# Graph network on one core: narrower edge placing in the first loop, one count sum for two, a product input in PSUM

## Chip, cores and metric

The kernel runs on one core of a Trainium2 chip. The metric is device time in microseconds. TensorE (PE; its weight loads are shown apart, as PEld), VectorE (DVE), ScalarE (ACT), GpSimd (POOL) and SyncE (SP) have a queue each; a line number such as L580 is a line of the kernel before.

## What is computed

3,125 nodes with 128 features, 53,125 directed edges sorted by destination, 8 edge types and 16 numbers on each edge. Four graph networks follow each other, each with a residual and a layer norm. The sums over edges are what costs:

```
# network 0, twice:           trans = h @ edge_W[l][type];  agg = segment_sum(trans[type, src], dst);  h = relu(gru(agg, h))
# network 1, three times:     agg = segment_sum(x W[type] / count(type, dst), dst);  h = relu(agg + x root + b)
# network 2 (graph conv.):    agg = segment_sum(x[dst] / sqrt(deg * deg), src)
# network 3:                  mean of edge_attr by src and by dst, joined to x, two dense layers
```

## The kernel before

Nodes stand in 25 blocks (`TB`) of 126 (`BS`), edges in 52 groups (`NG`) of 8 tiles (`G`) of 128. Every engine has its own program; the order between engines is set by semaphores alone, written out by hand.

**The first loop** (52 groups; 13 passes of 4, `PASSES` and `SUB`; lines 579 to 616 for PE, 966 to 986 for ACT, 1224 to 1292 for DVE, 512 to 517 for POOL, 453 to 458 for SP) does three things with each group of 1,024 edges:
1. It gathers the messages of network 0 (POOL, eight indirect DMAs into `msg`, four slots) and sums them by destination on PE (L600) with the `onehot` that DVE makes (L1228). The row numbers of a group's gathers are copied for POOL by ACT (`stage`, L964), two groups ahead (`AHEAD`); that copy stands at the head of ACT's turn for a group, behind the big copies of the group before.
2. It counts. `mark` (24 columns per tile: eight type flags, which DVE writes at L1253 over the loaded DMA data, and the 16 edge numbers) times `onehot` gives sums by destination on partitions 32 to 55 (L605), and `own`, the flags of the source's block, times the same `onehot` gives counts on partitions 64 to 88 (L608). DVE adds both to `nodes` (L1286, L1288).
3. It places each edge in a slot. PE ranks the edge within its source's block (L594, L595), DVE turns the rank into a slot's lane and column (L1259 to L1271, releasing `slot_known`) and builds `lane1h` (L1276). ACT builds `big`, for each tile a row of 500 columns that is 1 at the edge's column and 0 elsewhere: eight Abs of 500 columns (L980) and one Relu over 4,000 (L984). PE then adds `lane1h` times `big` into all 500 columns of bank 7 (`place`, L580), one group late. A block has 5 quarters (`QS`) of 512 slots, that is 4 columns each, so column = block * 20 + quarter * 4 + rank mod 4.

A matmul of float32 is two instructions in the records, so 8 tiles are 16.

**After the loop** `slots` (L1390 to L1409) reads bank 7 and makes the lists for later stages while the first GRU starts. Layers 1 to 4 each spread the node rows into `NQ` = 125 chunks of 512 slots (PE L706, ACT L1000, stored by SP to `chunks`), gather windows from them (POOL into `rec`) and sum them (PE L731, DVE L1494, and L1512 in layers 2 to 4). A run-time flag (`judge`) sends all layers to a slow general path if an assumption on the graph fails.

**The last gather stage** (networks 2 and 3): for 100 steps, POOL gathers 5 tiles into `gmsg` (four slots), DVE makes `ghot` (L1667), PE sums (L892). Beside it, 52 groups of edge numbers are summed by source: DVE makes the flag `ahi` (L1640) and multiplies it with the numbers into `aprod` by 16 instructions (L1646), ACT makes `alane`, PE sums (L899). The 52 groups stand beside the first 87 steps.

Of the kernel before, what the change touches and what calls it, by code (L numbers as in the profile page):

```python
# [14 lines left out]
I32 = mybir.dt.int32  # L15
# [36 lines left out]
NTILE = NQ * 4  # L52
CAP = QS * SPAN
# [30 lines left out]
DST_ROWS, SRC_ROWS, SB_ROWS = slice(32, 32 + TC), slice(64, 64 + A), slice(64, 64 + TB)  # L84
# [42 lines left out]
def graph_kernel(nc, xT_d, dst_rows_d, dst_d, src_d, typ_d, mark_d, w_d, b_d, iota_d, out_d):  # L127
    with ExitStack() as ctx:
# [53 lines left out]
        flags = sb("flags", [P, 5])  # L182
# [11 lines left out]
        with ExitStack() as loop_buffers:  # L194
# [3 lines left out]
            big = one("big", [P, 2, 4096])  # L198
# [12 lines left out]
            mark = one("mark", [P, SUB, G * TC])  # L211
            idx_buf = one("idx_buf", [P, SUB, G], I32)
# [11 lines left out]
        with ExitStack() as slot_buffers:  # L224
# [23 lines left out]
            with ExitStack() as gcn_buffers:  # L248
# [10 lines left out]
                ahi = three("ahi", [P, 2, G * TB])  # L259
# [26 lines left out]
        ROWS = 6144  # L286
        ZERO = 4096
# [72 lines left out]

        def feed(k):
            return x if k == 2 else h
# [17 lines left out]
        def _(eng):  # L380
# [4 lines left out]
            eng.dma_start(flat[0:NG, ROWS:ROWS + GE].bitcast(I32), dst_rows_d).then_inc(q("loaded"), 16)  # L385
# [23 lines left out]
            def layer(k):  # L409
                for i in range(NQ):  # L410
# [4 lines left out]
                    eng.dma_start(x1_d[i * P:(i + 1) * P, 0:cols], xs[:, i % XS, 0:cols])\  # L415
# [14 lines left out]
                if k == 1:  # L430
                    eng.wait_ge(q("inv_ready"), 1)
                    eng.dma_start(inv_d, acc[32:32 + T, 0:NU]).then_inc(q("inv_stored"), 16)
# [60 lines left out]
        def _(eng):  # L493
# [59 lines left out]
            for g in range(NGG):  # L553
                if g >= MSLOTS:
                    eng.wait_ge(q("gcn_sum"), g - MSLOTS + 1)
                for t in range(GT):
                    c = g * GT + t
# [5 lines left out]
        def _(eng):  # L563
# [13 lines left out]
            def first_loop():  # L577
                def place(slot):
# [3 lines left out]
                    last.then_inc(q("placed"), 1)  # L582

                eng.sem_inc(q("count_mm"), SUB)
                eng.sem_inc(q("placed"), 1)
                eng.wait_ge(q("zeros"), 1)
                mm(ps[:, 7, 0:NTILE], wt("ones"), flat[:, ZERO:ZERO + NTILE], start=True, stop=False, skip_group_check=True)
                with eng.Fori(0, PASSES) as it:
                    for s in range(SUB):
                        g = it * SUB + s  # L590
                        own = sb1h[:, s % 2, :].rearrange("p (b t) -> p b t", t=G + 1)
                        ahead = sb_seen[:, s % 2, :].rearrange("p (b t) -> p b t", t=G + 1)
                        eng.wait_ge(q("sb_known"), g + 1)
                        mm(ps[:, 4 + s % 2, 0:TB * G], wt("before"), own[:, :, 1:G + 1], start=True, stop=False)  # L594
                        mm(ps[:, 4 + s % 2, 0:TB * G], wt("ones"), ahead[:, :, 0:G], start=False, stop=True)\  # L595
                            .then_inc(q("rank_mm"), 1)
                        eng.wait_ge(q("onehot"), g + 1)
                        eng.wait_ge(q(f"gathered_{s}"), (it + 1) * (16 * G))
                        for t in range(G):
                            last = mm(ps[:, s % 2, 0:P], msg[:, s, t, :], onehot[:, s % 2, t, :], start=t == 0,  # L600
                                      stop=t == G - 1)
                        last.then_inc(q("summed"), 1)
                        eng.wait_ge(q("marked"), g + 1)
# [1177 lines left out]
```

## Time and profile before

| | us |
|---|---|
| median of 3 runs (lowest, highest) | 3360.91 (3352.05, 3370.67) |
| the profiled execution | 3351.45 |
| its span in the trace | 3349.6 |
| PE busy | 2837.0 (85%) |
| PE weight loads busy | 2312.1 (69%) |
| DVE busy | 2005.9 (60%) |
| POOL busy | 1552.7 (46%) |
| ACT busy | 1062.1 (32%) |

Busy shares are means over stages with different limits, so the table says little of any one stage; the views by stage stand below. PE's busy time counts modelled ends of pipelined matmuls; the pace of PE is read from one start to the next.

### The profile page before, as it was taken

The numbers are of one execution on the slowest core, as the hardware profiler recorded it, in microseconds if no ns is written. First come the engines' busy times: TensorE is split into PE (matmuls) and PEld (weight loads), VectorE is DVE, ScalarE is ACT, GpSimd is POOL, SyncE is SP. The second block draws the span as 40 slices with busy tenths as digits, with TensorE's granted clock in tenths as the row PEclk, the third lists the DMA queues.
The fourth block names the chain that finished last, engine by engine and source line by source line (L and its number), as shares of the span: only waits on it lengthen the run. The fifth ranks groups of instructions, "written<-read, shape, count | busy, mean of one in ns | idle before, by whom it ended". The sixth has DMA issues, their size and how long they took to land.

```text
span 3349.6 us, 49106 instructions
## 1 busy us (share of the span) xinstructions
PE 2837.0 (85%) x16338; PEld 2312.1 (69%) x16338; DVE 2005.9 (60%) x6739; ACT 1062.1 (32%) x1751; POOL 1552.7 (46%) x1641
## 2 busy tenths in 40 slices
PE   6999999997658998779987799877999876677757
PEld 2666666664658985769987799877998544444545
DVE  5665555555377866737754877534775755555524
ACT  2666766763321113430014300143001222222301
POOL 1666565630115640016630166202662777777771
PEclk9999999999879999999999999999998888888867
DMA  6211111112757651777867777677872222222221
GB/s 249 54 50 49 51 50 48 51 28 68 253 170 205 185 145 45 247 240 225 247 182 251 235 229 238 187 249 232 247 243 80 58 55 54 52 57 57 54 52 29
DMA packets 229115, 460.27 MB, mean 137 GB/s; under 512 B 40682, under 2 KB 95338, under 8 KB 228397
## 3 DMA queue, kind: packets, MB, share of 16 engines
q0 software_dynamic: 76992, 217.59, 23.7%
q1 hardware_dynamic: 151924, 240.14, 22.5%
q8 instruction: 112, 1.84, 0.2%
q14 instruction: 87, 0.70, 0.1%
HBM read 309.93 MB, written 147.65 MB: 137 GB/s over the span
## 4 chain that ended last, share of the span: by engine, by line
PE 56%; POOL 16%; DMA 15%; issue 6%; DVE 3%; ACT 3%; SPq 0%; DVEq 0%; POOLq 0%; ACTq 0%
PE ps L731 20%; POOL gmsg L495 15%; DMA chunks<-xs 14%; PE ps L580 11%; PE ps L717 5%; PE ps L706 3%; PE ps L600 3%; PE ps L605 3%; PE ps L608 2%; ACT xs L1000 2%; DMA rec<-chunks,idx 1%; PE ps L765 1%; PE ps L666 1%; POOL rec L495 1%; PE ps L750 1%
## 5 line engine op out<-in xcount | busy, mean ns | idle before, releaser
L495 POOL DMA_INDIRECT rec<-chunks,idx x596 | 584.6, 981 | 926.2 <-DMA chunks<-xs 654.5
L731 PE MATMUL ps<-dhot,rec 128*128 128x168 f32 x4768 | 701.3, 309 | 42.4 <-DMA rec<-chunks,idx 33.1
L731 PEld LDWEIGHTS ps<-dhot,rec 128*128 128x128 f32 x4768 | 693.8, 192 | 48.3 <-issue 33.5
L706 PE MATMUL ps<-hrow,shot 126*128 126x128 f32 x4000 | 514.0, 290 | 191.5 <-ACT xs L1000 155.3
L706 PEld LDWEIGHTS ps<-hrow,shot 126*128 126x128 f32 x4000 | 489.6, 203 | 215.8 <-ACT xs L1000 178.3
L495 POOL DMA_INDIRECT gmsg<-gcn_rows,gcn_idx x500 | 539.0, 1078 | 208.7 <-issue 151.5
L1494 DVE TENSOR_SCALAR dhot<-iota,dcode 128x168 f32<-128x168 f32 x2384 | 567.1, 308 | 65.2 <-PE ps L731 60.1
L495 POOL DMA_INDIRECT msg<-messages,idx_buf x416 | 398.0, 957 | 319.6 <-ACT idx_buf L964 201.9
L1479 DVE TENSOR_SCALAR shot<-srow,lane_no 126x512 f32<-126x512 uint8 x500 | 238.1, 486 | 317.4 <-PE ps L706 248.7
L1000 ACT ACTIVATE xs<-ps 128x512 f32<-128x512 f32 x500 | 287.4, 597 | 433.1 <-DMA chunks<-xs 331.6
L580 PE MATMUL ps<-big,lane1h 128*128 128x500 f32 x848 | 369.3, 589 | 0.0
L892 PE MATMUL ps<-ghot,gmsg 128*128 128x126 f32 x1000 | 169.2, 330 | 194.9 <-DMA gmsg<-gcn_rows,gcn_idx 190.6
L980 ACT ACTIVATE tmp<-iota,slot_col 128x500 f32<-128x500 f32 x416 | 256.3, 699 | 224.6 <-DVE slot_col L1271 224.6
L899 PE MATMUL ps<-aprod,alane 128*128 128x400 f32 x832 | 319.2, 541 | 2.4 <-DVE aprod L1646 2.4
L892 PEld LDWEIGHTS ps<-ghot,gmsg 128*128 128x128 f32 x1000 | 155.7, 237 | 224.1 <-issue 200.6
L580 PEld LDWEIGHTS ps<-big,lane1h 128*128 128x128 f32 x848 | 156.8, 190 | 180.1 <-issue 180.1
L899 PEld LDWEIGHTS ps<-aprod,alane 128*128 128x128 f32 x832 | 171.2, 212 | 125.1 <-issue 30.3
L1646 DVE TENSOR_TENSOR aprod<-ahi,amark 128x208 f32<-128x208 f32 x832 | 235.6, 359 | 1.8
L1009 ACT ACTIVATE acc<-ps,bias 128x252 f32<-128x252 f32 (+1 forms) x39 | 18.0, 462 | 681.7 <-PE ps L720 681.7
L1099 ACT ACTIVATE alane<-tmp,w 128x1024 f32<-128x1024 f32 x52 | 59.7, 1149 | 429.8 <-PE ps L899 429.8
L1667 DVE TENSOR_SCALAR ghot<-iota,gcn_lo 128x126 f32<-128x126 f32 x500 | 109.7, 305 | 143.3 <-PE ps L892 143.1
L984 ACT ACTIVATE big<-tmp,w 128x4000 f32<-128x4000 f32 x52 | 188.8, 3631 | 1.7
(239 smaller groups left out, 2801.2 us busy)
## 6 DMA issues: line engine op xcount, KB each, us to landing
chunks<-xs SPq DMA_DIRECT2D x375, 256.0 KB, 4.7
tmp<-inverse_counts SPq DMA_DIRECT2D x36, 1008.0 KB, 9.9
chunks<-xs SPq DMA_DIRECT2D x125, 258.0 KB, 4.5
srow<-lanes_of_slots SPq DMA_DIRECT2D x100, 320.0 KB, 4.4
messages<-big SPq DMA_DIRECT2D x25, 504.0 KB
rec<-chunks,idx POOLq DMA_INDIRECT x596, 4.0
gmsg<-gcn_rows,gcn_idx POOLq DMA_INDIRECT x500
msg<-messages,idx_buf POOLq DMA_INDIRECT x416
```

The lines of the kernel that those rows point to most:

```text
L495: eng.indirect_dma_start(buf, None, table, bass.IndirectOffsetOnAxis(ap=index, axis=0)).then_inc(sem, 16)
L580: last = mm(ps[:, 7, 0:NTILE], lane1h[:, slot, t, :], big[:, slot, t * NTILE:(t + 1) * NTILE], start=False, stop=False, skip_group_check=True)
L706: last = mm(ps[:, STAGE1_BANKS[i % 3], j * P:(j + 1) * P], shot[0:BS, i % SS, j * P:(j + 1) * P], hrow[0:BS, sb_, :], start=True, stop=True)
L731: last = mm(ps[:, 4 + i % 2, (v % 3) * WT:(v % 3 + 1) * WT], rec[:, v % RS, j * P:(j + 1) * P], dhot[:, v % DS, j * WT:(j + 1) * WT], star ...
L892: last = mm(in_chunk(ps[:, b // CB, :], b // CB, b), gmsg[:, g % MSLOTS, t, :], ghot[:, g % 3, t, :], start=c % (4 * QS) == 0, stop=c % (4 ...
L899: last = mm(ps[:, 7, 0:TB * A], alane[:, a % 2, t, :], aprod[:, a % 2, t, :], start=a == 0 and t == 0, stop=a == NG - 1 and t == G - 1)
L980: last = act(away[:, t * NTILE:(t + 1) * NTILE], iota[:, 0:NTILE], ACT.Abs, scale=-1.0, bias=slot_col[:, s, t:t + 1])
L984: act(big[:, s % 2, 0:G * NTILE], away, ACT.Relu, scale=-1.0, bias=wt("ones")[:, 0:1])\
L1000: act(xs[:, i % XS, 0:4 * P], ps[:, STAGE1_BANKS[i % 3], :], ACT.Copy).then_inc(q("x1_evac"), 1)
L1479: vec.tensor_scalar(shot[0:BS, i % SS, :], srow[0:BS, s_ % NS, (i % QS) * SPAN:(i % QS + 1) * SPAN], lane_no1[0:BS], None, ALU.is_equal).t ...
L1494: last = vec.tensor_scalar(dhot[:, v % DS, j * WT:(j + 1) * WT], iota[:, 0:WT], dcode[:, v, j:j + 1], None, ALU.is_equal)
L1646: last = vec.tensor_tensor(aprod[:, a % 2, t, b0 * A:b1 * A].rearrange("p (b a) -> p b a", a=A), hi[:, t, b0:b1].unsqueeze(2).to_broadcast ...
```

## The change

**Placing.** The 500 columns are put in another order: column = quarter * 100 + block * 4 + rank mod 4. Since edges are sorted by destination, a block's rank grows evenly with the group number, so that a group's edges lie in three neighbouring quarters. ACT and PE work on a window of 300 columns (`NEAR`), that moves: quarters 0 to 2 in passes 0 to 4, 1 to 3 in passes 5 to 7, 2 to 4 in passes 8 to 12. The loops are split for it, into three on PE and five on ACT. An edge outside its window would be lost, so placed edges are counted afterwards (`slots`) and `judge` compares with `EDGES` from two sums (the count's upper part times 16, and its lower four bits); this takes the place of the check on a block's capacity.

**Counts.** One matmul per tile with 56 columns of weights (`marks`: 25 block flags, 7 empty columns, 24 of the old `mark`) gives both counts on partitions 64 to 119, and DVE adds them with one instruction. DVE writes the block flags and the type flags into `marks`; ACT copies the 16 edge numbers from `mark` into it. `marks` has two buffers, and the loads of `mark` now wait for that copy.

**Product input.** `ahi` moves from SBUF (two buffers) to bank 6 of PSUM (one buffer).

**What follows from these.** Buffers are laid out anew at the start (`big` shrinks to 2 x 2,400, the zeroing of it waits for the table's stores, the first loops of PE and ACT wait for that). The chunks of the layers are spread by quarter first instead of by block first, and stored to the same places as before. The last stage gathers its columns through `gcn_tile` in the old order of slots.

```diff
+QCOLS = 4 * TB
+NEAR = 3 * QCOLS
+SEGMENTS = ((0, 5), (5, 8), (8, PASSES))
-DST_ROWS, SRC_ROWS, SB_ROWS = slice(32, 32 + TC), slice(64, 64 + A), slice(64, 64 + TB)
+DST_ROWS, SRC_ROWS, SB_ROWS = slice(96, 96 + TC), slice(32, 32 + A), slice(64, 64 + TB)
+TYPE_ROWS, COUNT_ROWS = slice(96, 96 + T), slice(64, 96 + TC)
+MC, MT = 32 + TC, 32
-            big = one("big", [P, 2, 4096])
+            big = one("big", [P, 2, G * NEAR])
+            marks = one("marks", [P, 2, G, MC])
+        def near_passes():
+            for at, (p0, p1) in enumerate(SEGMENTS):
+                ends_here = at < len(SEGMENTS) - 1
+                yield p0, p1 - ends_here, [at] * SUB
+                if ends_here:
+                    yield p1 - 1, p1, [at] * (SUB - 1) + [at + 1]
+        def gcn_tile(n):
+            r = n % (4 * QS)
+            return r // 4 * QCOLS + n // (4 * QS) * 4 + r % 4
...
# SyncE, loads of mark
-                    eng.wait_ge(q("count_mm"), it * SUB + s + 1)
+                    eng.wait_ge(q("attr_kept"), it * SUB + s + 1)
# SyncE, layer: where a chunk is stored
-                    eng.dma_start(x1_d[i * P:(i + 1) * P, 0:cols], xs[:, i % XS, 0:cols])\
+                    at = (i % TB * QS + i // TB) * P
+                    eng.dma_start(x1_d[at:at + P, 0:cols], xs[:, i % XS, 0:cols])\
...
# TensorE, first loop (one of three loops)
-                        last = mm(ps[:, 7, 0:NTILE], lane1h[:, slot, t, :], big[:, slot, t * NTILE:(t + 1) * NTILE],
+                        last = mm(ps[:, 7, at * QCOLS:at * QCOLS + NEAR], lane1h[:, slot, t, :],
+                                  big[:, slot, t * NEAR:(t + 1) * NEAR],
                                   start=False, stop=False, skip_group_check=True)
-                        for t in range(G):
-                            mm(ps[DST_ROWS, 2 + s % 2, 0:P], mark[:, s, t * TC:(t + 1) * TC], onehot[:, s % 2, t, :],
-                               start=t == 0, stop=t == G - 1)
-                        for t in range(G):
-                            last = mm(ps[SB_ROWS, 2 + s % 2, 0:P], own[:, :, t + 1], onehot[:, s % 2, t, :],
-                                      start=t == 0, stop=t == G - 1)
+                            eng.wait_ge(q("attr_kept"), g + 1 + SUB)
+                            for t in range(G):
+                                last = mm(ps[COUNT_ROWS, 2 + s % 2, 0:P], marks[:, s % 2, t, :], onehot[:, s % 2, t, :],
+                                          start=t == 0, stop=t == G - 1)
...
# ScalarE, first loop (one of five loops)
+                            eng.wait_ge(q(f"mark_loaded_{s}"), (it + 1) * 16)
+                            eng.wait_ge(q("count_mm"), g + (SUB - 1))
+                            act(marks[:, s % 2, :, MT + T:], by_group(mark[:, s, :], TC)[:, :, T:], ACT.Copy)\
+                                .then_inc(q("attr_kept"), 1)
                             eng.wait_ge(q("slot_known"), g + 1)
                             eng.wait_ge(q("tile_ready"), g + 1)
                             for t in range(G):
-                            last = act(away[:, t * NTILE:(t + 1) * NTILE], iota[:, 0:NTILE], ACT.Abs, scale=-1.0,
+                                last = act(away[:, t * NEAR:(t + 1) * NEAR], iota[:, ats[s] * QCOLS:ats[s] * QCOLS + NEAR], ACT.Abs, scale=-1.0,
                                            bias=slot_col[:, s, t:t + 1])
...
-                        act(big[:, s % 2, 0:G * NTILE], away, ACT.Relu, scale=-1.0, bias=wt("ones")[:, 0:1])\
+                            act(big[:, s % 2, :], away, ACT.Relu, scale=-1.0, bias=wt("ones")[:, 0:1])\
# VectorE, first loop
-                        eng.wait_ge(q(f"mark_loaded_{s}"), (it + 1) * 16)
-                        vec.tensor_tensor(by_group(mark[:, s, :], TC)[:, :, 0:T],
+                        vec.tensor_tensor(marks[:, s % 2, :, 0:TB], over_lanes(iota[:, 0:TB], G), over_tiles(src_sb[:, tiles], TB),
+                                          ALU.is_equal)
+                        vec.tensor_tensor(marks[:, s % 2, :, MT:MT + T],
...
-                        st.did(vec.tensor_tensor(nodes[DST_ROWS, ds(base, P)], ... ps[DST_ROWS, 2 + s % 2, 0:P], ALU.add))
-                        vec.tensor_tensor(nodes[SB_ROWS, ds(base, P)], ... ps[SB_ROWS, 2 + s % 2, 0:P], ALU.add)
+                        vec.tensor_tensor(nodes[COUNT_ROWS, ds(base, P)], ... ps[COUNT_ROWS, 2 + s % 2, 0:P], ALU.add)
# VectorE, slots
+                st.did(vec.tensor_scalar(none_f, src1_i, 0.0, None, ALU.is_gt))
                 vec.tensor_copy(src1[:], src1_i).then_inc(q("src1_ready"), 1)
...
+                st.do(vec.tensor_reduce(ok_f[:], none_f, AX.X, ALU.add))
+                st.do(vec.tensor_copy(placed_i[:, 0:1], ok_f[:]))
+                st.did(vec.tensor_scalar(placed_i[:, 1:2], placed_i[:, 0:1], 4, None, ALU.arith_shift_right))
+                st.did(vec.tensor_scalar(placed_i[:, 2:3], placed_i[:, 0:1], 15, None, ALU.bitwise_and))
+                st.settle()
+                st.did(vec.tensor_copy(flags[:, 4:6], placed_i[:, 1:3]))
...
# VectorE, last gather stage
             def attr(a):
                 if a >= 2:
                     eng.wait_ge(q("attr_mm"), a - 1)
-                hi = by_group(ahi[:, a % 2, :], TB)
+                if a >= 1:
+                    eng.wait_ge(q("attr_prod"), a)
+                hi = by_group(ps[:, 6, P:P + G * TB], TB)
```

## Rows read from the trace of the kernel before

**Rows 1.** Stretches (start:end, length, busy us (xcount) per engine, clock, DMA).

```profile
101.00:740.00 639.00, 639.00 (x3464) 434.05 (x3463) 377.48 (x1627) 439.84 (x508) 374.75 (x392) 1.00 0.18 48
...
2586.00:3190.00 604.00, 447.81 (x1769) 304.12 (x1769) 355.40 (x1341) 171.96 (x442) 472.55 (x430) 0.87 0.24 55
3190.00:3278.00 88.00, 50.15 (x219) 37.91 (x217) 18.23 (x68) 0.00 (x0) 66.49 (x71) 0.65 0.23 52
```

**Rows 2.** Waits, 100 to 740 us: who waited for whom, us, times, longest.

```profile
ACT tmp L980 <- DVE slot_col L1271: 197.5, 51, 3.9
...
POOL msg L495 <- ACT idx_buf L964: 133.5, 49, 6.1
```

**Rows 3.** Timeline of one loop group: start, us, what, [idle before].

```profile
512.94 6.97 PE L580 MATMUL ps<-big,lane1h 128*128 128x500 f32 x16
...
514.16 0.37 DVE L1246 TENSOR_TENSOR sb1h<-iota,src_sb 128x200 f32<-128x200 f32 x1
...
515.01 3.63 ACT L984 ACTIVATE big<-tmp,w 128x4000 f32<-128x4000 f32 x1
515.11 1.67 DVE L1228 TENSOR_SCALAR onehot<-iota,dst_lo 128x128 f32<-128x128 f32 x8
...
519.75 0.50 PE L594 MATMUL ps<-sb1h,w 128*128 128x200 f32 x2
...
520.43 1.95 PE L600 MATMUL ps<-onehot,msg 128*128 128x128 f32 x16
...
522.31 1.60 PE L605 MATMUL ps<-onehot,mark 128*24 128x128 f32 x13
...
522.53 2.14 DVE L1276 TENSOR_SCALAR lane1h<-iota,slot_lane,payload 128x128 f32<-128x128 f32 x8
...
525.52 0.69 PE L580 MATMUL ps<-big,lane1h 128*128 128x500 f32 x1
```

**Rows 4.** Groups by line, whole span.

```profile
L495 POOL DMA_INDIRECT msg<-messages,idx_buf x416 | 398.0, 957 | 319.6 <-ACT idx_buf L964 201.9 <-issue 117.8
...
L980 ACT ACTIVATE tmp<-iota,slot_col 128x500 f32<-128x500 f32 x416 | 256.3, 699 | 224.6 <-DVE slot_col L1271 224.6
...
L984 ACT ACTIVATE big<-tmp,w 128x4000 f32<-128x4000 f32 x52 | 188.8, 3631 | 1.7
...
L1483 DVE TENSOR_REDUCE deg_part<-shot 126x1 f32<-126x512 f32 x125 | 85.8, 686 | 4.3
...
L1268 DVE CAST slot_lane<-rank_i 128x8 f32<-128x8 int32 x52 | 9.1, 175 | 1.8
```

**Rows 5.** Timeline of GpSimd, loop start.

```profile
98.05 0.95 POOL L495 DMA_INDIRECT msg<-messages,idx_buf  x1 [0.30 <-issue]
105.15 0.95 POOL L495 DMA_INDIRECT msg<-messages,idx_buf  x1 [6.15 <-ACT idx_buf L964]
```

**Rows 6.** Timeline, end of the loop.

```profile
739.38 13.68 PE L580 MATMUL ps<-big,lane1h 128*128 128x500 f32 x32
...
753.10 0.68 DVE L1393 CAST agg_rows<-ps 128x500 int32<-128x500 f32 x1 [12.90 <-PE ps L580]
```

**Rows 7.** Tile gmsg: count, duration ns min/median/max, first and last start.

```profile
L495 POOL DMA_INDIRECT gmsg<-gcn_rows,gcn_idx x500: 943/947/3575, 2586.3 to 3276.9; - x167
```

**Rows 8.** The chain of waits, end of the last stage.

```profile
3276.89 4.95 DMA gmsg<-gcn_rows,gcn_idx
```

**Rows 9.** Timeline, products of the last stage beside a gather.

```profile
2898.48 4.52 DVE L1646 TENSOR_TENSOR aprod<-ahi,amark 128x208 f32<-128x208 f32 x16
...
2900.25 3.57 POOL L495 DMA_INDIRECT gmsg<-gcn_rows,gcn_idx  x1 [0.30 <-issue]
```

**Rows 10.** Timeline, window sums of a layer.

```profile
1561.43 1.02 POOL L495 DMA_INDIRECT rec<-chunks,idx  x1 [0.30 <-PE ps L731]
1562.46 0.68 DVE L1512 TENSOR_TENSOR agg_rows<-ps,tmp 128x504 f32<-128x504 f32 x1 [0.19 <-PE ps L731]
1562.75 0.95 POOL L495 DMA_INDIRECT rec<-chunks,idx  x1 [0.30 <-issue]
```

More of the change, by code:

```diff
@@ L582, in place @@
                     last.then_inc(q("placed"), 1)
+                eng.wait_ge(q("zeros"), 1)
                 eng.sem_inc(q("count_mm"), SUB)
                 eng.sem_inc(q("placed"), 1)
[L586 to L598, printed above, removed]
-                        for t in range(G):
[L600 to L603, printed above, removed]
-                        for t in range(G):
-                            mm(ps[DST_ROWS, 2 + s % 2, 0:P], mark[:, s, t * TC:(t + 1) * TC], onehot[:, s % 2, t, :],
-                               start=t == 0, stop=t == G - 1)
-                        for t in range(G):
-                            last = mm(ps[SB_ROWS, 2 + s % 2, 0:P], own[:, :, t + 1], onehot[:, s % 2, t, :],
-                                      start=t == 0, stop=t == G - 1)
-                        last.then_inc(q("count_mm"), 1)
-                        eng.wait_ge(q("tile_ready"), g + 1)
-                        eng.wait_ge(q("lane_ready"), g + 1)
-                        place((s + 1) % 2)
@@ new lines, in first_loop @@
+                mm(ps[:, 7, 0:NTILE], wt("ones"), lanes_flat[:, GE:GE + NTILE], start=True, stop=False, skip_group_check=True)
+                for at, (p0, p1) in enumerate(SEGMENTS):
+                    with eng.Fori(p0, p1) as it:
+                        for s in range(SUB):
+                            g = it * SUB + s
+                            own = sb1h[:, s % 2, :].rearrange("p (b t) -> p b t", t=G + 1)
+                            ahead = sb_seen[:, s % 2, :].rearrange("p (b t) -> p b t", t=G + 1)
+                            eng.wait_ge(q("sb_known"), g + 1)
+                            mm(ps[:, 4 + s % 2, 0:TB * G], wt("before"), own[:, :, 1:G + 1], start=True, stop=False)
+                            mm(ps[:, 4 + s % 2, 0:TB * G], wt("ones"), ahead[:, :, 0:G], start=False, stop=True)\
+                                .then_inc(q("rank_mm"), 1)
+                            eng.wait_ge(q("onehot"), g + 1)
+                            eng.wait_ge(q(f"gathered_{s}"), (it + 1) * (16 * G))
+                            for t in range(G):
+                                last = mm(ps[:, s % 2, 0:P], msg[:, s, t, :], onehot[:, s % 2, t, :], start=t == 0,
+                                          stop=t == G - 1)
+                            last.then_inc(q("summed"), 1)
+                            eng.wait_ge(q("marked"), g + 1)
+                            eng.wait_ge(q("attr_kept"), g + 1 + SUB)
+                            for t in range(G):
+                                last = mm(ps[COUNT_ROWS, 2 + s % 2, 0:P], marks[:, s % 2, t, :], onehot[:, s % 2, t, :],
+                                          start=t == 0, stop=t == G - 1)
+                            last.then_inc(q("count_mm"), 1)
+                            eng.wait_ge(q("tile_ready"), g + 1)
+                            eng.wait_ge(q("lane_ready"), g + 1)
+                            place((s + 1) % 2, at)
@@ L860, in _ @@
             for b in range(TB):
-                last = mm(ps[0:BS, 3, b:b + 1], block_of(nodes, b)[32:32 + T], wt("ones")[32:32 + T, 0:1], start=True,
+                last = mm(ps[0:BS, 3, b:b + 1], block_of(nodes, b)[TYPE_ROWS], wt("ones")[TYPE_ROWS, 0:1], start=True,
                           stop=True)
@@ L1236, in first_loop @@
                 with eng.Fori(0, PASSES) as it:
[L1237 removed]
+                    st.enter(it, 10 * SUB)
                     for s in range(SUB):
```

97 lines of the change are left out of this document (50 added, 47 removed).

## Prediction

> **What bounds the kernel now.** I read the stretches first, then the waits, then the timeline inside each stage that the change touches.
>
> Two stages are touched in their pace. In the first loop PE is busy for the whole of its 639 us, at a granted clock of 1.00, the upper level of 2.4 GHz [rows 1]; ACT waits for DVE, and POOL for the row numbers that ACT copies [rows 2]. One group shows why. Placement starts at 512.94 and the next at 525.52, so a group takes 12.58 us, and between them PE goes from one item to the next without a pause: 6.81 us placing (to 519.75), 0.68 ranking, 1.88 summing (520.43 to 522.31), 3.21 for both counts [rows 3]. The loop is PE's own work.
>
> In the last gather stage PE is busy 448 of 604 us, DVE 355, at a clock of 0.87, while POOL issues gathers from 2586.3 to 3276.9 [rows 1, 7]. That is 690.6 us for 499 steps, 1.384 us each, and POOL's pause between two is 0.30 where nothing holds it [rows 5, 9]; with the median of 0.947 a step would be 1.25 us. This stage is POOL's: the chain at its end is the last gather landing, 4.95 us after its issue began [rows 8].
>
> **The first loop, part by part.**
>
> *Placing.* 16 instructions of 500 columns took 6.81 us, 0.4256 each; four of 200 took 0.68, 0.170 each. So a column costs 0.852 ns and 300 columns 0.255 us; 16 of them take 4.09.
>
> *Counts.* 32 instructions of 128 columns behind 24 or 25 weight columns took 3.21 us, 0.100 each; 16 behind 128 weight columns took 1.88, 0.1175 each [rows 3]. The merged ones have 56 weight columns, so 16 take 1.60 to 1.88; I take 1.73, between them. PE per group: 4.09 + 0.68 + 1.88 + 1.73 = 8.38 us, 4.20 less.
>
> *ACT.* 639 us hold 50.8 groups, so it works 439.84 / 50.8 = 8.66 us per group [rows 1]. A column costs (3631 - 699) / 3500 = 0.838 ns [rows 4]. Abs loses 8 x 200 columns and Relu 1600, 1.34 us each; the new copy of 128 columns is 0.699 less 372 columns, 0.39 us. New: 6.4 us.
>
> *DVE.* 377.48 / 50.8 = 7.43 us per group, plus one comparison of 200 columns (0.37, as L1246 [rows 3]), less one small add. At most 7.8 us.
>
> *POOL.* Eight gathers, each 0.947 to 0.957 and a pause of 0.30 [rows 4, 5, 7]: 10.0 to 10.06 us. It was covered by PE's 12.58. With PE at 8.38, nothing covers it: POOL is late next, and a third of what PE saves is worth nothing. Two things may lengthen it. A gather beside a burst of DVE tensor_scalar took 1.02 us, 0.07 more [rows 10]; the loop's bursts are 1.67 + 2.14 us [rows 3], some three of eight gathers, 0.21. The two comparisons with both inputs in SBUF may cost up to 0.1 each. So 10.0 to 10.4, and I take 10.15, because the loop's own mean of 0.957 holds such events already.
>
> *Can the others keep to 10.15?* The new waits are these. ACT's copy stands ahead of its wait for slot_known, and needs a `mark` load and the count two groups back; queued behind it are Abs, Relu and then the next group's row numbers. Take the sum of group g to start when its gathers land, 3.7 us after the end of POOL's turn. Sum, count and placement end 7.7 us later, ranking 0.7 later, DVE's rank steps about 2, ACT's Abs and Relu about 6: together 20, and then the row numbers for three groups on can be staged. Three turns of POOL are 30 us. The wait costs nothing; if ACT were over 10 us it would. The loads of `mark` wait for ACT's copy instead of the count; they are four groups ahead.
>
> *The sum of the loop.* POOL's 24th gather started at 98.05, and then it waited until 105.15 for row numbers that stand behind the first Abs and Relu [rows 5]. ACT's turn is 2.68 shorter and 0.39 longer, so this becomes 102.9. From there 49 groups x 10.15 = 497.4, to 600.3. The last gather begins 1.25 earlier and lands 4.95 later, 604.0; then 1.88 + 1.73 + two placements of 4.09 = 615.8. Before, the last placements end at 739.38 + 13.68 = 753.06 [rows 6]. Saving: 137 us (125 at 10.4, 144.6 at 10.0).
>
> **Loop edges.** Three loops on PE and five on ACT instead of one each: no row shows the price of a restart. ACT has 3.7 us spare per group and PE 1.8, so I take 3 us for all, between 0 and 10. Zeroing moves between buffers of about the same size while PE and DVE are still at the state products: nothing, and 2 us if it isn't covered.
>
> **`slots`.** DVE starts at once at the loop's end [rows 6] and the GRU waits for it. New: a comparison of 500 columns (at most the 0.68 of L1393), a sum over 500 (0.69, as 512 in L1483), and four small ones of 0.175 [rows 4, 6]: 2.07; part may stand beside PE's products, so 1 to 2.1. I take 2. The additions to `judge` stand in a layer where DVE waits for stores: nothing, else 1.
>
> **The last gather stage.** While DVE's 16 products run (4.52 us), a gather took 3.57 us instead of 0.95 [rows 9]. Against that, in a layer DVE's L1512 reads one input in PSUM and one in SBUF, and the gather that starts inside its 0.68 us took 0.95 [rows 10]. The change gives L1646 just this pair of inputs. All that may come back is 690.6 - 499 x 1.25 = 66.8 us. I keep 12 back: 5 for the 52 instructions of L1640, whose inputs stay in SBUF, and 7 for the tensor_scalar bursts and for the first steps, where PE rather than POOL may be late. Gain 55, between 0 and 66. DVE is not the next bound: even if each product with a PSUM input took 0.4 us, 16 make 6.4 per edge group, against 1.69 steps x 5 x 1.25 = 10.6 us of POOL. The single buffer is waited for only by DVE itself, after its own products.
>
> By the Trainium skill, page "SBUF — State Buffer", section "Who interferes with whom", an instruction of DVE with at most one input in SBUF and outside the two-port modes doesn't contend with GpSimd, and one with two such inputs contends where GpSimd reads. The trace agrees, 3.57 against 0.95 us; by the rule the gain would be close to the 66.8.
>
> **Layers.** Spreading by quarter moves as many bytes, from and to the same places. PE wants all node rows by its 24th chunk instead of its 120th, but ACT queues all the copies of rows ahead of its first chunk. Nothing.
>
> **Sum.** 3351.45 (the profiled execution) - 137 - 55 + 3 + 2 = 3164. The median of the runs shown is 9.5 us above that execution, whose time is below all three; I go half way and say 3168.
>
> **Rivals.**
>
> A. *The product's move gives nothing*, since POOL is held up by something else in DVE's burst, or the steps are then set by PE. For: PE has work for 72 to 74% of that stage at a clock of 0.87. Against: the pair of rows above, and PE waits rather than POOL. Time: 3168 + 55 = 3223.
>
> B. *PE stays the loop's bound because its clock falls.* It will wait some 1.8 of 10.15 us for gathers, where before it never did. In stretches in which it waited for gathers the clock was 0.87 with 74% busy and 0.65 with 57% busy [rows 1], so partly at the lower level of 1.2 GHz. At 0.87 a group would be 9.6 us and POOL still decides; at 0.65, 12.9 us, and the loop is (12.9 - 10.15) x 49 = 135 us longer: 3303. It decides from a mean clock below 8.38 / 10.15 = 0.83. Against: with 8.38 of 10.15 us of work at full clock the loop is fuller than either stretch, and as PE slows it is busy all the time, where the clock was 1.00.
>
> C. *Slower: DVE shuts POOL out in the loop.* If each gather had to wait out every burst that it meets, a group would take POOL 10.0 + 1.67 + 2.14 + 2 x 0.37 = 14.55 us. The loop would end at 831, 78 us later, and with the 55 of the last stage the time is 3384. It decides from 13.97 us per group; between 13.6 and 14.3 nothing would be measured. Against: the gather beside the burst in rows 10 took 0.07 more, and the loop's mean is 0.957. For: POOL has so far waited for ACT in this loop, so that its phase against DVE was always the same; now it slides.
>
> The same section of that page says of the two-port modes, which copies and tensor_scalar can enter, that the engine that issues first holds the pair for the whole instruction and the other fully blocks. By this rule C's bursts would count in full. The trace doesn't bear that out, with 1.02 against 0.95 us.
>
> D. *The change doesn't do what it says:* an edge falls outside its window, the count is short of 53125, and all layers take the general path: 52 x 25 steps of at least 1.88 us, 2.4 ms, five times over, so above 15 ms. Against: a block of sources gets 2125 edges over 52 groups, 40.9 a group. A window of 300 columns holds 1536 ranks; at the first change (group 20, about rank 800, needed 512) and at the second (group 32, about 1290, needed 1024) the margin is over 250, and the ranks that end a window (1536 and 2048) are over 700 away.
>
> **How the numbers follow.** The forecast has 0.79 and its own range is 3143 to 3190 (loop at 10.0 to 10.4, product at 66 to 45, edges 0 to 10, and the 9.5 us between execution and median). A has 0.12, B 0.05, C 0.03, D 0.01. The range reaches from 3143 to A's 3225 and leaves out B, C, D and a little at the ends. Half a per cent, 17 us, is about what a measurement of this kernel can tell from no change. Faster: forecast, A, B, 0.96. No change: 0.01, out of C near its point of decision. Slower: 0.02 of C and D, 0.03.
>
> **What would show it.** In the changed trace: place instructions 0.255 us apart; PE per group waiting 1 to 2 us for the DMA of `msg` ahead of its sums; POOL without a wait for ACT after its first three groups, at 10.0 to 10.4 us a group; the last placement ending near 616; gathers beside L1646 at 0.95 with none above 2 us, and the stage's gathers over 630 to 645 us. The prediction is wrong if POOL still waits for ACT in the loop, if the gathers' mean there goes above 1.05, or if the median of `gmsg` stays and its mean too.

## The result: 51.66 ms, because 76 edges fall outside their windows

The changed kernel takes 51659.94 us (median of 10 runs, 51638.84 to 51682.73) against 3362.74 us (10 runs, 3349.71 to 3381.62) before: a ratio of 15.361, 95% interval 15.327 to 15.396. That is rival D of the prediction, which had a chance of 0.01.

The page of the kernel after: its span, the rows of tenths of TensorE and of its clock over 40 slices, and four of its costliest groups.

```profile
span 51660.8 us, 408630 instructions
...
PE   7555555654444444544444445444444465555555
...
PEclk9666666666666666766666667666666676666666
...
L664 PE MATMUL ps<-gen_1h,gen_msg 128*128 128x128 f32 x104000 | 22814.1, 408 | 25141.9 <-DVE gen_1h L1384 16719.0
...
L1391 DVE TENSOR_TENSOR acc<-acc,ps 128x128 f32 x6500 | 1868.5, 287 | 25219.1 <-PE ps L664 25219.1
L1384 DVE TENSOR_SCALAR gen_1h<-iota,gen_lo,gen_w 128x128 f32<-128x128 f32 x31200 | 8349.1, 344 | 172.0
L1387 DVE TENSOR_SCALAR gen_1h<-iota,gen_lo 128x128 f32<-128x128 f32 x20800 | 4311.0, 282 | 93.3
```

The buffers that begin with `gen_` belong to the general path. Its sum L1391 ran 6500 times, which is 5 layers x 52 groups x 25 blocks: all five layers took it. The tile `bad_flag` shows when that was decided (in each row the count, the duration as min/median/max in ns, the first and the last start in us):

```profile
L393 POOLq TENSOR_LOAD <-bad_flag x5: 288/296/299, 1116.6 to 42753.8; - x5
...
L1482 DVE CAST bad_flag<-bad_f x1: 143/143/143, 775.5 to 775.5; 128x1 int32<-128x1 f32 x1
```

At 775.5 us `judge` had found the count of placed edges below 53125, and each layer reads the flag afterwards. One layer's steps in the timeline of the kernel after (start, us, engine and instruction, idle before):

```profile
1555.63 1.66 DVE L1387 TENSOR_SCALAR gen_1h<-iota,gen_lo 128x128 f32<-128x128 f32 x8
...
1557.34 3.78 PE L664 MATMUL ps<-gen_1h,gen_msg 128*128 128x128 f32 x16 [2.80 <-DVE gen_1h L1387]
1561.28 0.29 DVE L1391 TENSOR_TENSOR acc<-acc,ps 128x128 f32 x1 [3.99 <-PE ps L664]
1562.01 0.17 DVE L1379 SCALAR_TENSOR_TENSOR gen_lo<-iota,gen_key 128x8 f32 x1 [0.45 <-DVE acc L1391]
```

DVE and PE take turns: DVE writes the selections and waits 3.99 us for PE, PE works and waits 2.80 for DVE. Against the same kernel with its windows mended (3186.5 us, below) a step costs (51660.8 - 3186.5) / 6500 = 7.46 us on average; of that 6.58 us are the step itself here (from one L1387 to the next, at 1555.63 and 1562.21), and the rest is what lies between groups and between layers, and the longer steps of the three layers that use L1384.

What the blind sum was about lies ahead of the flag and can be read all the same. The stretches of the kernel after, in the columns of [rows 1]: the first loop, and a thousand microseconds of the general path.

```profile
101.00:600.00 499.00, 434.89 (x2578) 358.05 (x2576) 371.31 (x1586) 306.89 (x548) 380.05 (x389) 1.00 0.23 60
...
1500.00:2500.00 1000.00, 522.26 (x2368) 481.71 (x2368) 312.69 (x1480) 0.00 (x0) 47.32 (x60) 0.61 0.01 3
```

PE, busy for 639 of 639 us before, is now busy for 434.89 of 499, still at a granted clock of 1.00. The waits of that stretch, where [rows 2] had POOL waiting 133.5 us for ACT:

```profile
POOL msg L514 <- issue: 116.7, 383, 0.3
PE ps L621 <- DMA msg<-messages,idx_buf: 64.1, 45, 1.9
...
POOL msg L514 <- ACT idx_buf L982: 3.9, 6, 2.3
```

POOL has nothing to wait for but the pause between two of its own gathers, and PE waits for what POOL gathers. One group in the timeline, where [rows 3] had 12.58 us of PE without a gap:

```profile
300.24 1.95 PE L627 MATMUL ps<-onehot,marks 128*56 128x128 f32 x16
...
302.13 4.31 PE L599 MATMUL ps<-big,lane1h 128*128 128x300 f32 x16
...
303.11 0.94 POOL L514 DMA_INDIRECT msg<-messages,idx_buf  x1 [0.30 <-issue]
304.17 1.68 DVE L1251 TENSOR_SCALAR onehot<-iota,dst_lo 128x128 f32<-128x128 f32 x8
304.36 0.94 POOL L514 DMA_INDIRECT msg<-messages,idx_buf  x1 [0.30 <-issue]
...
306.27 0.50 PE L615 MATMUL ps<-sb1h,w 128*128 128x200 f32 x2
306.61 0.50 PE L616 MATMUL ps<-sb_seen,w 128*128 128x200 f32 x2
...
308.29 0.91 PE L621 MATMUL ps<-onehot,msg 128*128 128x128 f32 x6 [1.18 <-DMA msg<-messages,idx_buf]
```

The end of the loop, which answers to [rows 6], and the tile `gmsg`, which answers to [rows 7]. The layers between them took the general path, so that only the count, durations and the length of the stage compare: 42767.8 - 42137.8 = 630.0 us, with a longest gather of 1.32 us.

```profile
612.50 8.35 PE L599 MATMUL ps<-big,lane1h 128*128 128x300 f32 x32
...
620.88 0.68 DVE L1415 CAST agg_rows<-ps 128x500 int32<-128x500 f32 x1 [7.87 <-PE ps L599]
```

```profile
L514 POOL DMA_INDIRECT gmsg<-gcn_rows,gcn_idx x500: 940/944/1319, 42137.8 to 42767.8; - x167
```

### The profile page after: what moved, and what is told of

It is laid out like the page before. It is cut to its first block, busy times and chain, and to the rows that moved or that the text cites. A ratio compares the mean times of both kernels' runs of the same rounds, so it can differ in the third digit from the quotient of the medians.

```text
span 51660.8 us, 408630 instructions
## 1 busy us (share of the span) xinstructions
PE 25848.3 (50%) x120752; PEld 23526.0 (46%) x120752; DVE 17812.9 (34%) x72400; ACT 994.7 (2%) x1903; POOL 4727.1 (9%) x5489
## 3 DMA queue, kind: packets, MB, share of 16 engines
q8 instruction: 115, 1.88, 0.0%
## 4 chain that ended last, share of the span: by engine, by line
PE 48%; DVE 29%; issue 11%; POOL 7%; DVEq 4%; DMA 2%; ACT 0%; POOLq 0%; SPq 0%; ACTq 0%
PE ps L664 44%; DVE gen_1h L1384 15%; DVE gen_1h L1387 8%; DVE acc L1391 4%; POOL gen_msg L514 3%; DVE gen_lo L1379 2%; DVEq L1374 2%; POOL gen_w L514 2%; PE ps L750 1%; DMA chunks<-xs 1%; POOL gmsg L514 1%; DVEq L1391 1%; DMA gen_w<-inverse_counts,gen_stage 1%; DVEq L1379 1%; POOL msg L514 1%
## 5 line engine op out<-in xcount | busy, mean ns | idle before, releaser
L664 PE MATMUL ps<-gen_1h,gen_msg 128*128 128x128 f32 x104000 | 22814.1, 408 | 25141.9 <-DVE gen_1h L1384 16719.0
L664 PEld LDWEIGHTS ps<-gen_1h,gen_msg 128*128 128x128 f32 x104000 | 21003.4, 308 | 26954.7 <-DVE gen_1h L1384 17818.0
L1391 DVE TENSOR_TENSOR acc<-acc,ps 128x128 f32 x6500 | 1868.5, 287 | 25219.1 <-PE ps L664 25219.1
L1384 DVE TENSOR_SCALAR gen_1h<-iota,gen_lo,gen_w 128x128 f32<-128x128 f32 x31200 | 8349.1, 344 | 172.0
L1387 DVE TENSOR_SCALAR gen_1h<-iota,gen_lo 128x128 f32<-128x128 f32 x20800 | 4311.0, 282 | 93.3
L1379 DVE SCALAR_TENSOR_TENSOR gen_lo<-iota,gen_key 128x8 f32 x6500 | 1084.7, 167 | 6845.1 <-DMA gen_w<-inverse_counts,gen_stage 3595.2
L514 POOL DMA_INDIRECT gen_msg<-messages,gen_stage x1664 | 1574.4, 946 | 656.5 <-issue 493.0
L514 POOL DMA_INDIRECT gen_w<-inverse_counts,gen_stage x1248 | 1177.4, 943 | 380.3 <-issue 380.3
L514 POOL DMA_INDIRECT gen_msg<-gcn_rows,gen_stage x416 | 393.8, 947 | 160.9 <-issue 120.1
```

The costliest lines, as they stand in the source:

```text
L514: eng.indirect_dma_start(buf, None, table, bass.IndirectOffsetOnAxis(ap=index, axis=0)).then_inc(sem, 16)
L664: last = mm(ps[:, 0, 0:P], gen_msg[:, t, :], gen_1h[:, t, :], start=t == 0, stop=t == G - 1)
L1379: gst.do(vec.scalar_tensor_tensor(out=gen_lo[:], in0=iota[:, ds(b, 1)].to_broadcast([P, G]), scalar=-float(P), in1=gen_key[:, tiles], op0= ...
L1384: last = vec.tensor_scalar(gen_1h[:, t, :], iota[:, 0:P], gen_lo[:, t:t + 1], gen_w[:, t:t + 1], ALU.is_equal, ALU.mult)
L1387: last = vec.tensor_scalar(gen_1h[:, t, :], iota[:, 0:P], gen_lo[:, t:t + 1], None, ALU.is_equal)
L1391: gst.do(vec.tensor_tensor(acc[:, block_b], acc[:, block_b], ps[:, 0, 0:P], ALU.add))
```

## Experiments

**1. Which edges are lost.** The graph is an input, so the ranks can be counted from it. Blocks 0 to 23 hold 126 source nodes each, the last 3125 - 24 x 126 = 101. Its 1692 edges reach 948 ahead of group 31, 982 ahead of group 32, 1018 ahead of group 33. The window that passes 8 to 12 use holds ranks from 1024 on. With four groups to a pass, and the step taken in the last group of the pass before (`near_passes` in the diff), the window moves at group 31, one group ahead of the 32 that the prediction reckoned with. So 34 edges of group 31, 36 of group 32 and 6 of group 33 have ranks below 1024: 76, all of block 24. Counted in the same way, with the step one pass later (group 35) no edge is lost: the block is then at 1082, 58 ranks clear. A threshold lowered by just as many tells this count from any other cause of the flag.

```diff
# need_53049, need_53050: the windows as changed, another threshold in judge
-vec.tensor_scalar(bad_code[:], ok_f[:], float(EDGES), None, ALU.is_lt)
+vec.tensor_scalar(bad_code[:], ok_f[:], float(EDGES - 76), None, ALU.is_lt)   # need_53049
+vec.tensor_scalar(bad_code[:], ok_f[:], float(EDGES - 75), None, ALU.is_lt)   # need_53050
# window_at_9
-SEGMENTS = ((0, 5), (5, 8), (8, PASSES))
+SEGMENTS = ((0, 5), (5, 9), (9, PASSES))
```

> The changed kernel with its windows as they are, judged against 53,049 edges instead of 53,125; the sums it computes lack the edges that were not placed. Counted from the input, the windows miss 76 edges, all with sources in the last block, in groups 31 to 33, so 53,049 are placed. Theory W: the count suffices, the fast path is taken, 3150 to 3175 us. Rival J: 51,660 us, unless the count were wrong by no more than 76.

> As the last, but judged against 53,050 edges, one more. Theory W: one edge short, so the general path and about 51,660 us. Rival J, with a count that is wrong by some other amount: the same time as with 53,049, whichever that is.

> The changed kernel with the second change of window one pass later: passes 0 to 4, 5 to 8, 9 to 12. Theory W (the fallback ran because edges of the last block of sources, which has only 101 nodes and so gets about 31 edges a group instead of 41, had ranks under 1024 when the third window began): no edge is lost, the general path is not taken, and the time is what the stages of the changed kernel's own trace add up to, 3351 - 132 (loop ends at 621 instead of 753) - 62 (gathers of the last stage at 0.950 instead of 1.078) + 3, so 3150 to 3175 us. Rival J (the new count of placed edges or the judgement on it is itself at fault, whatever is placed): 51,660 us again. Rival O (another of the flags is raised): 51,660 us again.

Measured, one run each: 3190.67 us with the threshold at 53049, and 51630.57 us at 53050. One unit of the threshold moves the time by 48 ms, so exactly 53049 edges are placed. The pages' first lines:

```profile
span 3188.9 us, 47623 instructions
```

```profile
span 51628.8 us, 408630 instructions
```

With the second step at pass 9 the time is 3186.85 us (5 runs, 3182.13 to 3188.95) against 3360.73: ratio 0.9482, interval 0.9461 to 0.9502. The windows are the whole cause, and the rest of the change is worth 5%. The expectations for `need_53049` and `window_at_9` had 3150 to 3175 us, so both came out 12 to 16 us above their range; experiment 5 is about that.

**2. A window of 400.** If POOL sets the pace of the loop, PE has time to spare, and a wider window with one step costs nothing while it clears the margin at both ends.

```diff
-NEAR = 3 * QCOLS
-SEGMENTS = ((0, 5), (5, 8), (8, PASSES))
+NEAR = 4 * QCOLS
+SEGMENTS = ((0, 8), (8, PASSES))
```

> The changed kernel with windows of 400 of 500 columns and one change of window, after pass 7 (quarters 0 to 3, then 1 to 4). Theory W: no block of sources can be out of it by less than 400 ranks, so the fallback is not taken. Theory G (the loop is now POOL's, at 10.26 us a group): PE per group 8.58 + 16 x 0.085 = 9.94 us and ACT 7.7, both still under POOL, so the time equals that of the 300-column kernel with the later change within 8 us. Rival P (PE and its waits set the loop): 1.36 us x 52 = 71 us longer. Rival J: 51,660 us.

Measured: 3177.26 us (3174.34 to 3185.05), ratio 0.9465, interval 0.9443 to 0.9487. It beats the kernel before, and it isn't slower than `window_at_9`, from which its interval doesn't tell it apart. Its median is 9.6 us lower although its loop ends later; the traces have that difference behind the loop, in stages that the windows don't touch (window sums of 1510.5 against 1525.2 us). The first loop of `window_at_9` and of this kernel, as stretches:

```profile
101.00:600.00 499.00, 436.63 (x2586) 359.48 (x2585) 371.31 (x1589) 308.50 (x551) 379.40 (x390) 1.00 0.23 61
```

```profile
101.00:600.00 499.00, 495.37 (x2582) 360.07 (x2581) 370.03 (x1583) 371.76 (x544) 377.98 (x388) 1.00 0.23 60
```

The 100 columns fill PE's idle time, 436.63 to 495.37 us, and POOL issues 388 gathers instead of 390. The last placing instruction starts at 622.8 instead of 617.9.

**3. Whose is the loop now?** Two kernels separate POOL from PE. One gives PE about 1.8 us more per group and POOL nothing; the other leaves out two of POOL's eight gathers per group (the messages of two tiles), and PE sums the rows of the group's first two tiles a second time in their place.

```diff
# counts_twice (on window_at_9): the count matmuls of a group run twice
+for t in range(G):
+    last = mm(ps[COUNT_ROWS, 2 + s % 2, 0:P], marks[:, s % 2, t, :], onehot[:, s % 2, t, :],
+              start=t == 0, stop=t == G - 1)
# six_gathers (on window_at_9)
-for t in range(G):
+for t in range(GATHERED):      # GATHERED = 6
...
-    last = mm(ps[:, s % 2, 0:P], msg[:, s, t, :], onehot[:, s % 2, t, :], start=t == 0,
+    last = mm(ps[:, s % 2, 0:P], msg[:, s, t % GATHERED, :], onehot[:, s % 2, t, :], start=t == 0,
```

> The changed kernel with the later change of window, and with the merged count done twice for each group (the second overwrites the first), so PE has 16 instructions more per group, about what the merging had saved. Theory G (POOL's 10.26 us a group set the loop, PE needs 8.58): PE at 10.2 to 10.4, so 0 to 15 us longer. Rival P (PE sets the loop): 1.7 us x 52 = 88 us longer.

> The changed kernel with the later change of window, and with six gathers instead of eight per group of the first loop; the sums use the six tiles in place of eight, so the messages of two tiles are left out. PE, ACT and DVE do the same work. Theory G: POOL falls from 10.26 to 7.7 us per group and PE's 8.58 become the bound: 49 x 1.68 = 82 us faster, or somewhat less if DVE's chain between two groups is over 8.6 us. Rival P: no change within 5 us.

Measured: `counts_twice` 3190.96 us (3189.05 to 3209.06), ratio 0.9499, interval 0.9438 to 0.9560; `six_gathers` 3107.81 us (3097.81 to 3118.53), ratio 0.9224, interval 0.9169 to 0.9279. In the traces the last placing instruction starts at 632.6 and 541.0 instead of 617.9. Stretch and wait of `counts_twice`:

```profile
101.00:600.00 499.00, 499.00 (x3287) 436.34 (x3286) 363.22 (x1549) 297.70 (x531) 373.26 (x386) 1.00 0.23 60
```

```profile
POOL msg L514 <- issue: 122.7, 379, 1.7
```

and of `six_gathers`, where POOL waits for the row numbers again:

```profile
101.00:520.00 419.00, 419.00 (x2538) 355.36 (x2537) 368.96 (x1566) 303.04 (x539) 287.87 (x294) 1.00 0.22 57
```

```profile
POOL msg L515 <- ACT idx_buf L983: 65.4, 48, 9.6
```

In the timeline of `counts_twice` the two sets of 16 instructions take 1.79 and 1.84 us from start to start. So 1.8 x 52 = 94 us more work for PE made the loop 14.7 us longer (the medians differ by 4 us, within the scatter): it fills the gap first, and then PE decides, at about 8.6 + 1.8 = 10.4 us a group against POOL's 10.26. Two gathers fewer gave 76.9 us back, where the expectation had 82, until PE was busy for 419 of 419 us. The loop of the changed kernel is POOL's, with PE 1.7 us a group behind.

**4. The product's input by itself,** taken out of the mended kernel and put alone into the kernel before.

```diff
# product_in_sbuf (on window_at_9); before_product_in_psum is the same edit the other way, on the kernel before
+ahi = three("ahi", [P, 2, G * TB])
...
-if a >= 1:
-    eng.wait_ge(q("attr_prod"), a)
-hi = by_group(ps[:, 6, P:P + G * TB], TB)
+hi = by_group(ahi[:, a % 2, :], TB)
```

> The changed kernel with the later change of window and with the product's flag back in SBUF in two buffers, as before the change. Theory G (the last stage is POOL's, and DVE's products with both inputs in SBUF hold its gathers up): gathers of that stage back from 0.950 to about 1.078 us, 60 to 66 us longer than with the flag in PSUM. Rival: the stage gets no longer by more than 5 us, because something else than the gathers sets it.

> The kernel before with only the product's flag moved to PSUM. Theory G: 60 to 66 us faster than before, 0.98 of it, since the stage does not depend on the rest of the change. Rival: under 10 us.

Measured: without it 3252.93 us (3248.84 to 3263.20), ratio 0.9661, interval 0.9606 to 0.9716; it alone 3299.28 us (3294.89 to 3313.10) against 3366.18, ratio 0.9798, interval 0.9742 to 0.9855. It alone gives 67 us. Between the kernel without it and `window_at_9` lie 66 us by the medians and 60 by the two ratios, since the two were measured beside different runs of the kernel before. The tile `gmsg` of `product_in_sbuf`, of `window_at_9` and of the kernel before with this part alone:

```profile
L515 POOL DMA_INDIRECT gmsg<-gcn_rows,gcn_idx x500: 940/944/3848, 2476.9 to 3182.9; - x167
```

```profile
L514 POOL DMA_INDIRECT gmsg<-gcn_rows,gcn_idx x500: 941/947/1130, 2474.8 to 3107.0; - x167
```

```profile
L495 POOL DMA_INDIRECT gmsg<-gcn_rows,gcn_idx x500: 939/945/1148, 2602.1 to 3232.3; - x167
```

The medians are the same, and only the longest gathers go. In the groups by line of these stretches the mean gather is 1109 ns with both inputs in SBUF and 954 with one in PSUM, which makes 706.0 against 632.2 us for the stage, 73.8 where 60 to 66 were expected. In the timeline of `window_at_9` three gathers start inside one burst of 16 products and take 0.94 or 0.95 us, where [rows 9] had one of 3.57 us:

```profile
2706.84 0.94 POOL L514 DMA_INDIRECT gmsg<-gcn_rows,gcn_idx  x1 [0.30 <-issue]
2706.89 4.46 DVE L1682 TENSOR_TENSOR aprod<-ps,amark 128x208 f32<-128x208 f32 x16
...
2708.09 0.95 POOL L514 DMA_INDIRECT gmsg<-gcn_rows,gcn_idx  x1 [0.30 <-issue]
2709.34 0.94 POOL L514 DMA_INDIRECT gmsg<-gcn_rows,gcn_idx  x1 [0.30 <-issue]
2710.59 0.94 POOL L514 DMA_INDIRECT gmsg<-gcn_rows,gcn_idx  x1 [0.30 <-issue]
```

The rule cited in the prediction (the Trainium skill, page "SBUF — State Buffer", section "Who interferes with whom") says that an instruction with at most one SBUF input, outside the two-port modes, doesn't contend with GpSimd. The trace agrees: no gather of the stage is over 1.13 us.

With both inputs in SBUF, not every gather is held up. Read one by one in the timeline of the kernel before, 37 of the stage's 500 gathers take over 1.2 us, at most one for each of the 52 bursts of products, and each of these ends 0.81 to 0.83 us after the burst's last product: in [rows 9] the burst ends at 2903.00 and the gather at 2903.82. All others, also those that start inside a burst, take 1.16 us at most. What picks the one that is held isn't shown. In the second trace of the kernel before and in `product_in_sbuf` 44 are held, in `window_at_9` none.

**5. The 19 us between 3168 and 3187.** One suspect was the order of the layers' stores: consecutive chunks now land five chunks apart.

```diff
# stores_in_order (on window_at_9)
-at = (i % TB * QS + i // TB) * P
+at = i * P
# before_stores_apart (on the kernel before): the other way
```

> The changed kernel with the later change of window, and with the layers' chunks stored one behind the other in the order in which they are made, as before the change, not to places five chunks apart. The gathers then fetch rows of other chunks, so the sums take wrong rows; the traffic is the same. Theory L (the new order of stores costs the layers 10 to 16 us: from the first window sum to the last the traces have 1520 to 1531 us in five kernels with it and 1510 in a sixth, 1509 and 1520 in two without): 10 to 16 us faster than with stores apart, ratio to before 0.944. Rival E (that is the scatter of one execution): same ratio, 0.948.

> The kernel before with its chunks stored to places five chunks apart, as the change does; the gathers then fetch rows of other chunks, so the sums take wrong rows. Theory L: 10 to 16 us slower than before, ratio 1.004. Rival E: ratio 1.000 within its interval.

> The kernel before once more, for a second trace. Theory E (scatter): the stretch from the first to the last window sum differs from the first trace's 1508.7 us by 5 us or more, and so may the tail behind the last gather, 72.7 us there and 78 to 81 in all others. Theory L: 1505 to 1512 again.

Measured: `stores_in_order` 3180.60 us (3174.03 to 3184.42), ratio 0.9458, interval 0.9441 to 0.9475; `before_stores_apart` 3368.52 us (12 runs, 3362.02 to 3381.31) against 3363.95, ratio 1.0014, interval 1.0003 to 1.0026. So stores five chunks apart cost 1 to 9 us by that interval, and not the 10 to 16 of Theory L. `stores_in_order` is 6 us under the median of `window_at_9`, which ran beside other runs of the kernel before, and the intervals of the two overlap. The traces don't show the cost in the window sums: 1515.4 us with the stores in order and 1514.4 in `before_stores_apart`. The second trace of the kernel before has a span of 3371.9 us, 22 us longer than the first, with nothing changed: their last placing instructions start at 752.1 us here and at 752.5 in the first, so the two differ behind the loop. The window sums take 1516.3 us, outside the 1505 to 1512 of Theory L, as Theory E had it. The stages of the three traces, in us, from the first and last starts in the tiles' rows:

| stage | before, 1st | before, 2nd | window_at_9 |
|---|---|---|---|
| last placing instruction starts | 752.5 | 752.1 | 617.9 |
| to the first chunk of the layers | 63.3 | 65.3 | 66.6 |
| to the first window sum | 212.7 | 212.6 | 214.4 |
| window sums | 1508.7 | 1516.3 | 1525.2 |
| to the first gather of the last stage | 49.1 | 51.6 | 50.7 |
| its gathers | 690.6 | 695.6 | 632.2 |
| rest | 72.7 | 78.4 | 79.5 |
| span | 3349.6 | 3371.9 | 3186.5 |

## Why the prediction was wrong, and what of it held

**The step that failed** is the "Against" of rival D: "a block of sources gets 2125 edges over 52 groups, 40.9 a group", with a rank of "about 1290" at the second change against the 1024 needed. It took the mean of the blocks for each of them, and put the change at group 32 instead of 31. The last block has 101 nodes instead of 126 and gets 1692 edges, and at the change it is at rank 948: not 250 ranks to spare but 76 short. At group 32 it would be at 982, still short, so it is the mean that failed. The rule for a window is set by the smallest block at the start of a window and by the largest at its end. The diff and the reference held all that was needed (node count, nodes to a block), and no trace could have shown it. The first step is safe by little: 579 ranks of this block ahead of group 19, 512 needed. At the windows' far ends the argument held, with a little less than the "over 700" to spare: the largest block has 886 ranks ahead of group 19, where the first window ends at 1536, and 1382 ahead of group 31, where the second ends at 2048.

**The price of the fall** was too low as well: at least 1.88 us a step, "above 15 ms", where a step takes 7.46. The 1.88 were PE's 16 matmuls at the full clock. By the rows of the groups above, a step of the general path has 22814.1 / 6500 = 3.51 us of PE (granted clock 0.61 in the stretch above, 0.644 over the whole execution), (8349.1 + 4311.0) / 6500 = 1.95 of selections on DVE, 0.29 of adding, 0.17 for the keys, all in a chain, and the remaining 1.54 goes into the hand-offs between them and into the time outside the steps. Even at my own price of 12 ms over the 3.2, a chance of 0.01 is worth 120 us, against the 187 to be gained; at 48.5 ms it is 485. I set neither beside the gain.

**The terms of the sum,** read in the mended kernel and against the mean of the two traces of before, since it was one short execution that the sum started from:

- *Loop with its edges:* -137 + 3 = -134 forecast, -134.4 measured. PE per group 8.38 forecast; by the starts in the timeline above 306.27 - 302.13 = 4.14 for placing (4.09 forecast) and 302.13 - 300.24 = 1.89 for the merged counts (1.73), with the unchanged 0.68 and 1.88 together 8.59. The 56 weight columns cost nearly as much as 128, 1.79 to 1.89 us for 16 instructions against 1.88. POOL per group 10.15 forecast, 499 / 389 x 8 = 10.26 measured. End of the loop 615.8 forecast, 620.9 in the trace after and 618.4 in the mended kernel. POOL waited 3.9 us for ACT, and PE 64.1 us in 49 groups, 1.3 a group; by the starts it is 10.26 - 8.59 = 1.7, because the modelled ends of matmuls count some of the wait as busy.
- *`slots`:* +2 forecast, +2.3 measured (66.6 against the mean of 63.3 and 65.3).
- *Product's input:* -55 forecast between 0 and -66; -60.9 in the traces, and 60 to 67 us by the kernels of experiment 4. Against the trace that the forecast started from it is 690.6 - 632.2 = 58.4 of the 66.8 that could come back. So 8.4 of the 12 us kept back were needed: 5.4 us in which POOL waited for PE (L910), which is one of the reasons it was kept back for, and some 3 by which gathers of 954 ns on average are above their median of 947. The 5 us for the comparison that keeps both inputs in SBUF don't show.
- *Layers:* 0 forecast; the window sums took 12.7 us more, their first one 1.8, the rest after the last gather 4.0. By the medians of `before_stores_apart` 1 to 9 us of it go to the order of the stores, though the window sums of its trace don't show them. What the others come from stays open: the window sums scatter between 1510.5 and 1531.2 us over the kernels that have the new loop, whatever else they have, and between 1508.7 and 1520.4 over those of before with their stores in order.

Together -174, by traces and by medians (3360.73 to 3186.85), against the -187 that I added up. The other 6 of the 19 us are the short execution: the median of before is 9.3 us above 3351.45, of which the prediction took in 3.5 (3168 against the unrounded 3164.5).

**The other rivals.** A, the product gives nothing: refuted by experiment 4 from both sides. B, PE's clock falls in the loop: refuted, 1.00 with PE busy 87% of it (434.89 / 499). It did fall for a moment behind that stretch: in the trace after, PE waits 2.14 us for the last gather, and the granted clock is 0.64 from 607.0 to 610.0 us and 0.75 from there to 612.5. The last sum and count take 5.4 us for it instead of 3.8. In the mended kernel the clock stays at 1.00 there. C, DVE shuts POOL out: refuted for the bursts of selections, and true on a small scale for the comparisons behind them. The gather that starts at 304.36, inside the burst of eight selections of 1.68 us, takes 0.94 us, and the mean over the stretch is 979 ns. But 21 of the 389 gathers take over 1.2 us, up to 1.48, and in the loop before none does. 20 of the 21 run beside a pair of comparisons with both inputs in SBUF, of which the change adds the first and moves the second's output, as here in the trace after:

```profile
264.36 1.48 POOL L514 DMA_INDIRECT msg<-messages,idx_buf  x1 [0.30 <-issue]
264.52 0.36 DVE L1275 TENSOR_TENSOR marks<-iota,src_sb 128x200 f32<-128x200 f32 x1
264.80 0.22 DVE L1277 TENSOR_TENSOR marks<-typ_f,iota 128x64 f32<-128x64 f32 x1
```

Each of the 20 ends 0.81 to 0.83 us after the second comparison, the same distance as in the last stage. The 21 cost 9.7 us together, 0.20 of POOL's 10.26 us a group, as much as the prediction allowed the two comparisons at the most. The Trainium skill's rule on two-port modes (page "SBUF — State Buffer", section "Who interferes with whom"), by which the engine that comes second is blocked for the whole instruction, is not tested by these selections, because no row shows that they ran in such a mode; one takes 290 ns on average, like a two-input add of as many columns (L1306, 284 ns). The prediction's reading of 1.02 against 0.95 us as evidence against the rule has the same gap.

## What to carry to other kernels

Where a change replaces "all" by "those that can occur", work the margin out for the smallest and the largest part, from the input if it is fixed, and not for the mean: the tail block of 101 nodes cost a factor of 15. A guard with a slow path behind it belongs in the sum with its own price, and that price is read from the chain of one step, not from its busiest engine. And when the engine that is relieved stops being the bound, the spare time buys safety: 400 columns instead of 300 made the loop's end 5 us later and the kernel no slower, and the step then needs rank 512 where the smallest block has 948.

## What the runs showed of the hardware that was not expected

- In the last stage gathers are held up by two-input vector instructions where both inputs are in SBUF and not where one is in PSUM. It is some gathers only, 37 to 44 of 500. Such a gather isn't held for the one instruction that it meets (0.28 us) but to the end of the burst of 16, and ends 0.82 us after it (3.57 and up to 3.85 us long); others that start inside the same kind of burst take 0.94 to 1.16 us.
- The mean granted clock of TensorE is 0.61 in the general path of the first layer, from 1500 to 2500 us: with PE and DVE taking turns and PE busy 522 of 1000 us, it runs for most of the time at the lower of its two levels (an estimate: if only 1.00 and 0.50 were granted, 78% of it), and the 16 matmuls of a step take 3.51 us on average over the whole execution, against 1.9 in the loop.
- Two executions of one unchanged kernel differ by 22 us in span, and all of it lies behind the first loop: 7.6 in the window sums, 5.0 in the last gathers, 5.7 behind them, the rest between. What lengthens them isn't shown, but for the last gathers, of which 44 instead of 37 are held up. A sum that starts from one profiled execution carries that along.
